# Graph attention: the adjacency laid out receivers last, logical masks over four tiles, edges clamped at zero on GpSimd

## The diff under test

The adjacency is handed to the kernel already transposed and cut into chunks (senders on the partitions, receivers last), so the turning in TensorE and the "no edge" passes of ScalarE and VectorE are gone; each DMA now lands edges as the masks use them, in two buffers of one chunk each. Edges are clamped at zero in place, with a max: for the first chunk on VectorE, for the other seven on GpSimd, in 28 instructions of 4096 bf16 elements a partition. The sign becomes a ReLU of s1 + s2. The masks are made over four sender tiles at a time, 2048 elements a partition: pos as a logical and of the ReLU and the edge, neg as a logical exclusive or of pos and the edge, with two buffers of each. The loops over chunks on GpSimd, SyncE, ScalarE and VectorE are unrolled, and the last head of a chunk has its tail in the first head of the next.

```diff
 def graph_attention(nc, io, keep):
-    QJ = N // 4
-    NP2 = NT // 2
-    STEPS = H * NP2
-    MASKS = 4
-    AHEAD = TPC
+    QUAD = 4
+    QH = NT // QUAD
+    HEADS = NC * H
+    QUADS = HEADS * QH
+    PIECES_ADJ = 4
+    JP = NT // PIECES_ADJ
+    TAIL_AT = {1: (0,), 2: (1,), 3: (2, 3), 4: (4, 5), 5: (6, 7, 8), 6: (9, 10), 7: (11,)}
...
-        nat = m.sb("ga_nat", [P, 4, TPC, QJ], BF16)
-        no_edge = m.sb("ga_no_edge", [P, NT, CH], BF16)
-        identb = m.sb("ga_identb", [P, P], BF16)
+        edge = [m.sb(f"ga_edge{b}", [P, NT, CH], BF16) for b in range(2)]
         s1b = m.sb("ga_s1b", [P, H, CH])
-        sign = m.sb("ga_sign", [P, 2, 2, CH], BF16)
-        pos = m.sb("ga_pos", [P, MASKS, 2, CH], BF16)
-        neg = m.sb("ga_neg", [P, MASKS, 2, CH], BF16)
+        above = [m.sb(f"ga_above{b}", [P, QUAD, CH], BF16) for b in range(2)]
+        pos = m.sb("ga_pos", [P, 2, QUAD, CH], BF16)
+        neg = m.sb("ga_neg", [P, 2, QUAD, CH], BF16)
...
         @block.gpsimd
         def _(pool):
-
-            pool.dma_start(identb[:], io["ident"]).then_inc(cast_in, 16)
-            for q in range(4):
-                pool.dma_start(nat[:, q], io["adj"][0:CH, q * QJ:(q + 1) * QJ].rearrange("(t p) j -> p t j", p=P)).then_inc(adj_in[q], 16)
-            with pool.Fori(1, NC) as c:
-                for q in range(4):
-
-                    pool.wait_ge(turned, c * NP2 + ((q + 1) * (NP2 // 4) - NP2))
-                    src = io["adj"][bass.ds(c * CH, CH), q * QJ:(q + 1) * QJ].rearrange("(t p) j -> p t j", p=P)
-                    pool.dma_start(nat[:, q], src).then_inc(adj_in[q], 16)
+            def clean(c, q):
+                pool.wait_ge(adj_in[c % 2][q], 16 * (c // 2 + 1))
+                piece = edge[c % 2][:, q * JP:(q + 1) * JP, :].rearrange("p j i -> p (j i)")
+                pool.tensor_scalar(piece, piece, 0.0, None, ALU.max).then_inc(edge_ready[c % 2][q], 1)
+
+            for c in range(NC):
+                if c >= 2:
+                    for q in range(PIECES_ADJ):
+                        clean(c - 1, q)
+                for q in range(PIECES_ADJ):
+                    if c >= 2:
+                        pool.wait_ge(neg_done, ((c - 2) * H + H - 1) * QH + (q + 1) * (QH // PIECES_ADJ))
+                    pool.dma_start(edge[c % 2][:, q * JP:(q + 1) * JP, :], io["adj"][c, :, q * JP:(q + 1) * JP, :]).then_inc(adj_in[c % 2][q], 16)
+            for q in range(PIECES_ADJ):
+                clean(NC - 1, q)
...
         @block.tensor
         def _(pe):
-            pe.wait_ge(cast_in, 16)
             with pe.Fori(0, NC) as c:
-                def turn(n):
-
-                    q, k, b = n // (NP2 // 4), n % (NP2 // 4), n % AHEAD
-                    if k == 0:
-                        pe.wait_ge(adj_in[q], c * 16 + 16)
-                    if n >= AHEAD:
-                        pe.wait_ge(no_edge_kept[n % 2], c * (NP2 // 2) + (n - AHEAD) // 2 + 1)
-                    for j in range(2):
-                        for it in range(TPC):
-                            last = pe.transpose(ps_t[b][:, j * CH + it * P:j * CH + (it + 1) * P],
-                                                nat[:, q, it, (2 * k + j) * P:(2 * k + j + 1) * P], identb[:])
-                    last.then_inc(turned, 1)
-
-                pe.wait_ge(sums_read, c * H)
-                for n in range(AHEAD):
-                    turn(n)
                 for h in range(H):
-                    if h == 1:
-                        for b in range(2):
-                            pe.wait_ge(no_edge_kept[b], c * (NP2 // 2) + NP2 // 2)
-                    if h > 1:
-                        pe.wait_ge(sums_read, c * H + (h - 1))
-                    for n in range(NP2):
-                        if h == 0 and n + AHEAD < NP2:
-                            turn(n + AHEAD)
-                        step = h * NP2 + n
-                        for r, (mask, ready, g) in enumerate(((pos, pos_done, keep.ge), (neg, neg_done, keep.gf))):
-                            pe.wait_ge(ready, c * STEPS + (step + 1))
-                            for j in range(2):
-                                jt = 2 * n + j
+                    pe.wait_ge(acc_free, c * H + (h + 1))
+                    for n in range(QH):
+                        for r, (mask, ready, used, g) in enumerate(((pos, pos_done, pos_used, keep.ge), (neg, neg_done, neg_used, keep.gf))):
+                            pe.wait_ge(ready, c * (H * QH) + (h * QH + n + 1))
+                            for j in range(QUAD):
+                                jt = QUAD * n + j
                                 for it in range(TPC):
 
                                     last = pe.matmul(acc[h % 2][:, it * 512 + r * GW:it * 512 + (r + 1) * GW],
-                                                     mask[:, step % MASKS, j, it * P:(it + 1) * P], g[:, jt * H + h, :],
+                                                     mask[:, n % 2, j, it * P:(it + 1) * P], g[:, jt * H + h, :],
                                                      start=jt == 0 and r == 0, stop=jt == NT - 1, skip_group_check=True)
-                        last.then_inc(mask_used, 1)
+                            last.then_inc(used, 1)
...
         @block.scalar
         def _(act):
-            with act.Fori(0, NC) as c:
-                def keep_edges(n):
-
-                    act.wait_ge(turned, c * NP2 + (n + 1))
-                    if n == 0:
-                        act.wait_ge(neg_done, c * STEPS)
-                    act.activation(no_edge[:, 2 * n:2 * n + 2, :], ps_t[n % AHEAD].rearrange("p (j i) -> p j i", j=2), ACT.Relu,
-                                   scale=-1.0, bias=1.0).then_inc(no_edge_kept[0], 1)
-
-                keep_edges(0)
-                for h in range(H):
-                    act.wait_ge(rows_in[h], c * 16 + 16)
-                    for n in range(NP2):
-                        step = h * NP2 + n
-                        act.wait_ge(pos_done, c * STEPS + max(0, step - 1))
-                        for j in range(2):
-                            last = act.activation(sign[:, n % 2, j, :], s1b[:, h, :], ACT.Sign, bias=keep.s2[:, 2 * n + j, h:h + 1])
-                        last.then_inc(signs, 1)
-                        if h == 0 and n % 2 == 0 and n + 2 < NP2:
-                            keep_edges(n + 2)
+            for g in range(HEADS):
+                c, h = g // H, g % H
+                act.wait_ge(rows_in[h], 16 * (c + 1))
+                for n in range(QH):
+                    quad = g * QH + n
+                    if quad >= 2:
+                        act.wait_ge(pos_done, quad - 1)
+                    for j in range(QUAD):
+                        last = act.activation(above[quad % 2][:, j, :], s1b[:, h, :], ACT.Relu, bias=keep.s2[:, QUAD * n + j, h:h + 1])
+                    last.then_inc(above_done, 1)
...
         @block.vector
         def _(dve):
-            with dve.Fori(0, NC) as c:
-                def keep_edges(n):
-                    dve.wait_ge(turned, c * NP2 + (n + 1))
-                    dve.tensor_scalar(no_edge[:, 2 * n:2 * n + 2, :], ps_t[n % AHEAD].rearrange("p (j i) -> p j i", j=2), 0.0, None,
-                                      ALU.is_le).then_inc(no_edge_kept[1], 1)
...
-                def make_pos(step):
-                    n = step % NP2
-                    dve.wait_ge(signs, c * STEPS + (step + 1))
-                    if step < NP2:
-                        dve.wait_ge(no_edge_kept[n % 2], c * (NP2 // 2) + (n // 2 + 1))
-                    dve.wait_ge(mask_used, c * STEPS + max(0, step + 1 - MASKS))
-                    dve.tensor_tensor(flat(pos[:, step % MASKS]), flat(sign[:, n % 2]), flat(no_edge[:, 2 * n:2 * n + 2, :]),
-                                      ALU.is_gt).then_inc(pos_done, 1)
-
-                def make_neg(step):
-                    n = step % NP2
-                    dve.wait_ge(pos_done, c * STEPS + (step + 1))
-                    dve.tensor_tensor(flat(neg[:, step % MASKS]), flat(pos[:, step % MASKS]), flat(no_edge[:, 2 * n:2 * n + 2, :]),
-                                      ALU.is_equal).then_inc(neg_done, 1)
-
-                keep_edges(1)
-                make_pos(0)
-                for h in range(H):
-                    for n in range(NP2):
-                        if h * NP2 + n + 1 < STEPS:
-                            make_pos(h * NP2 + n + 1)
-                        make_neg(h * NP2 + n)
-                        if h == 0 and n % 2 == 1 and n + 2 < NP2:
-                            keep_edges(n + 2)
-                        if h > 0 and n >= TAIL_AT:
-                            tail(h - 1, n - TAIL_AT)
-                for k in range(TAIL):
-                    tail(H - 1, k)
...
+            def flat(tile):
+                return tile.rearrange("p j i -> p (j i)")
+
+            def edges(quad):
+
+                n = quad % QH
+                return flat(edge[quad // (H * QH) % 2][:, QUAD * n:QUAD * (n + 1), :])
+
```

(180 more changed lines are left out.)

## The computation

```python
x = x + gnn(_layernorm(x), adj, W, a)          # x 4096 x 256, adj 4096 x 4096 int32
def gnn(x, adj, W, a):
    Wh = jnp.einsum('nf,hfo->hno', x, W)       # 4 heads of 64
    s1 = jnp.einsum('hno,ho->hn', Wh, a1)
    s2 = jnp.einsum('hno,ho->hn', Wh, a2)
    e = jax.nn.leaky_relu(s1[:, :, None] + s2[:, None, :], 0.2)
    e = jnp.where(adj[None, :, :] > 0, e, NEG_BIG)
    att = jax.nn.softmax(e, axis=-1)
    h_prime = jnp.einsum('hij,hjo->hio', att, Wh)
    return jnp.transpose(h_prime, (1, 0, 2)).reshape(N, H * F_OUT)
...
x = x + ffn(_layernorm(x), ...)                # attention, router, 8 experts: not touched
```

## Baseline

| what | value |
|---|---|
| time, median of 3 | 2816.98 us |
| the profiled execution's own time / its span | 2815.09 us / 2813.4 us |
| first DMA of the adjacency issued | 198.54 us |
| start of the last VectorE operation of the stage | 1088.91 us |
| 286 to 315 us, a stretch inside a chunk (29.00 us): busy | VectorE 29.00, TensorE 28.38 (322 matmuls), ScalarE 25.14, GpSimd 0 us; granted clock 1.00 |
| 140 to 1100 us: "no edge" on VectorE / on ScalarE | 64 of 685 ns / 64 of 1020 ns, mean |
| GpSimd's two-source multiply of 1040 f32, line 313, shortest of 8 | 1917 ns |
| the last adjacency matmuls of a head, seven in a row at 317.80 us | 0.75 us, one of them 0.248 us |

### Its profile

One profiled execution on the slowest core, in us unless ns is written; L12 is line 12 of the kernel. 1 busy time (PEld: TensorE's weight loads), 2 busy tenths in 40 slices (PEclk: granted clock), 3 DMA queues, 4 the chain that ended last, 5 costly groups with the idle time before them and its releaser, 6 DMA issues. The chain is left out here.

```text
span 2813.4 us, 51540 instructions
## 1 busy us (share of the span) xinstructions
PE 2386.1 (85%) x18714; PEld 2009.7 (71%) x18714; DVE 2200.2 (78%) x3980; ACT 1899.7 (68%) x3346; POOL 457.1 (16%) x463
## 2 busy tenths in 40 slices
PE   5609998898898893769999999999977169999997
PEld 3408888898898893656666666666656069999997
DVE  3378898998998997767899898888855347777775
ACT  1238787787797793235788888888856246776675
POOL 0150000000000000001000000000013645554553
PEclk9959999999999997888999999999988579999999
DMA  2016314224134002465222212113122376666663
GB/s 69 1 34 117 69 28 88 55 43 84 43 58 84 27 3 97 128 186 138 73 85 77 75 42 77 45 75 113 54 63 67 142 182 200 214 212 197 202 216 102
DMA packets 122275, 272.06 MB, mean 97 GB/s; under 512 B 27876, under 2 KB 72804, under 8 KB 114340
## 3 DMA queue, kind: packets, MB, share of 16 engines
q0 software_dynamic: 45504, 153.44, 20.6%
q1 hardware_dynamic: 76520, 115.27, 13.4%
HBM read 218.72 MB, written 83.67 MB: 107 GB/s over the span
## 5 line engine op out<-in xcount | busy, mean ns | idle before, releaser
L534 ACT ACTIVATE ga_sign<-ga_s1b,s 128x512 bf16<-128x512 f32 x1024 | 659.9, 712 | 83.2 <-DVE ga_pos L600 82.6
L511 PE MATMUL ga_acc<-ge,ga_pos 128*128 128x195 bf16 x4096 | 436.2, 250 | 25.1 <-DVE ga_pos L600 25.1
L1174 DVE TENSOR_REDUCE sa_mx<-sa_ps_n 128x1 f32<-128x512 f32 (+2 forms) x576 | 369.4, 645 | 107.4 <-PE sa_ps_n L1057 60.6
L511 PE MATMUL ga_acc<-gf,ga_neg 128*128 128x195 bf16 x4096 | 437.3, 249 | 18.3 <-DVE ga_neg L606 17.2
L1158 ACT ACTIVATE sa_ps_s<-sa_ps_s 128x512 f32<-128x512 f32 (+1 forms) x576 | 316.3, 549 | 118.4 <-PE sa_ps_s L1078 94.4
L511 PEld LDWEIGHTS ga_acc<-gf,ga_neg 128*128 128x128 bf16 x4096 | 343.5, 98 | 60.0 <-DVE ga_neg L606 56.8
L600 DVE TENSOR_TENSOR ga_pos<-ga_sign,ga_no_edge 128x1024 bf16<-128x1024 bf16 x512 | 356.5, 698 | 29.7 <-ACT ga_sign L534 21.0
L1197 DVE TENSOR_TENSOR sa_pl<-sa_ps_s,sa_ph 128x512 fp32r<-128x512 f32 (+1 forms) x576 | 365.3, 637 | 10.7 <-ACT sa_ph L1166 9.9
L511 PEld LDWEIGHTS ga_acc<-ge,ga_pos 128*128 128x128 bf16 x4096 | 354.2, 98 | 26.9 <-DVE ga_pos L600 26.3
L606 DVE TENSOR_TENSOR ga_neg<-ga_pos,ga_no_edge 128x1024 bf16<-128x1024 bf16 x512 | 357.3, 698 | 0.0
L1166 ACT ACTIVATE sa_ph<-sa_ps_s 128x512 fp32r<-128x512 f32 (+1 forms) x576 | 323.6, 562 | 16.9
(11 more groups left out here) (311 smaller groups left out, 5082.8 us busy)
## 6 DMA issues: line engine op xcount, KB each, us to landing
sorted_rows<-sa_zeros SPq DMA_DIRECT2D x16, 2120.0 KB, 7.6
ga_nat<-adj POOLq DMA_DIRECT2D x32, 1024.0 KB, 9.4
ga_s1b<-s_rows SPq DMA_DIRECT2D x32, 256.0 KB, 3.4
sa_qa<-q_high SPq DMA_DIRECT2D x64, 128.0 KB, 3.3
va<-pq_va SPq DMA_DIRECT2D x16, 260.0 KB, 5.2
gp_x<-x SPq DMA_DIRECT2D x4, 1024.0 KB, 9.6
ga_xr<-x SPq DMA_DIRECT2D x8, 512.0 KB, 11.6
out<-ga_out SPq DMA_DIRECT2D x8, 512.0 KB, 3.7
```

Source lines behind the costliest of these rows:

```text
L511: last = pe.matmul(acc[h % 2][:, it * 512 + r * GW:it * 512 + (r + 1) * GW], mask[:, step % MASKS, j, it * P:(it + 1) * P], g[:, jt * H + ...
L534: last = act.activation(sign[:, n % 2, j, :], s1b[:, h, :], ACT.Sign, bias=keep.s2[:, 2 * n + j, h:h + 1])
L1174: dve.tensor_reduce(mx[n % 2][:, it, kc:kc + 1], ps_n[f % 2][:, 0:cols], AX.X, ALU.max).then_inc(part_max[f % 2], 1)
```

## Expected

VectorE was taken to bound the stage: gains of 126 us, less some 5 us at the first chunk, against 112 us for 28 GpSimd clamps less perhaps a tenth, net some 20 us. Forecast 2797 us, range 2720 to 2870 us.

## Measured

Run time went up by 4.9%.

With the change the kernel takes 2956.07 us, the median of 4 runs (2953.59 to 2957.1), against 2816.4 us before, which is now the median of four runs. The ratio on record is 1.0486, with a 95% interval of 1.0457 to 1.0515 (the two medians alone give 1.0496). The forecast was 2797 us with a range up to 2870 us, so the time lies on the other side and outside the range. The profiled execution has a span of 2955.3 us. The profiled execution before had 2813.4 us. Nearly all of this difference of 141.9 us lies in the graph attention: it begins in both kernels with the first DMA of the adjacency at about 198 us, and its last VectorE operation starts at 1228.93 us after the change, 140.0 us later than the 1088.91 us of before.

What follows compares the result with a forecast made beforehand.

Steps and rivals of the forecast that it cites:

- the "no edge" passes: Graph attention, VectorE's path: 64 passes at about 0.6 us go away, 38 us less.
- the gain of the rest: VectorE's path without the clamps: 126 us from masks, "no edge" passes and seams, less some 5 us in the first chunk.
- The mechanism: VectorE beside GpSimd in SBUF: an operation with two SBUF inputs waits until GpSimd's instruction ends, 2.965 instead of 1.234 us.
- the size of a clamp: GpSimd's clamp of 4096 elements: about 4 us, from a 512-element fill and a 128-element one-source operation; 7.5 us at two-source pace.
- The loss per clamp: 28 clamps on GpSimd: 4 us each, 112 us, come back on VectorE, less perhaps a tenth.
- longer mask operations: VectorE's masks: 1024 of 0.60 us become 512 of 1.125 us, 38 us less.
- the seams between chunks: Seven seams between chunks of the graph attention: each loses about 7 us, 50 us in all.
- 5 us at the start of the stage: First chunk of the graph attention: it waits for its pieces, some 5 us off the gain.
- the wait for a clamped edge: Rival in the run with all clamps on VectorE: masks following a clamp cost, above 2850 us; no chance given.
- the logical masks or the layout: Rival in the run without clamps: these are slow by themselves, at or above 2816 us; no chance given.
- strongest way to the other side: GpSimd's clamps at the two-source pace: 28 times 7.5 us, 210 us, kernel about 2900 us; slower had 0.28.

## Looking back

### Why the prediction was wrong

**The main cause.** The kernel became slower because each of the 28 clamps on GpSimd keeps VectorE, the engine that bounds the stage, out of its mask operations for 8.4 us in the mean. With the clamps left out the kernel took 2738.45 us, against 2956.07 us with them: 217.6 us, or 7.8 us a clamp. Everything else in the change, taken together, makes the kernel faster, by 79 us. Of the 159 us between the forecast of 2797 us and the result, 117 lie in the clamps (217.6 where the forecast had 101) and 42 in the gain of the rest (79 where it had 121).

**The mechanism was right.** The prediction said that a VectorE operation with two SBUF inputs waits until GpSimd's instruction ends, from a multiply of two SBUF inputs in the kernel before (2.965 us beside GpSimd, 1.234 us alone). In the changed kernel the masks behave nearly so: 1.218 us in the median, up to 9.84 us beside a clamp, though the mask that stands is done 0.65 us before the recorded end of the clamp. 24 fills of the same size in place of the clamps, which write SBUF and read nothing, left every mask at 1.227 us or less, so it is GpSimd's reading that counts. A reduction that reads PSUM kept its 0.96 us though it began 0.43 us into a clamp.

The Trainium skill has the rule in "SBUF — State Buffer", section "Who interferes with whom": a VectorE instruction with two SBUF inputs contends with a GpSimd instruction that reads SBUF, and not with one that only writes it. This case's traces agree on both halves, with 9.84 us beside clamps and 1.227 us beside fills.

**The step that failed: the size of a clamp.** The prediction put 4096 elements at about 4 us, from a fill of 512 elements in 0.538 us and a one-source operation of 128 in 0.372 us, and took the 1.84 ns an element of a two-source multiply, 7.5 us, for the worst case. A clamp takes 10.9 us, 2.66 ns an element. That is its own pace: one of 2048 elements that ran while VectorE did nothing took 5.407 us, 2.64 ns an element. A fill is no measure of an operation that also reads (it takes 3.51 us for 4096 elements), and a one-source operation was not cheaper than a two-source one. The one row of the right kind, 128 elements in 0.372 us, gives 2.9 ns an element if nothing is taken off, and so 11.9 us for 4096. To reach only 4 us, each further element would have to take 0.9 ns, and most of the 0.372 us would have to be a fixed cost, for which the prediction gave no reason.

**The loss per clamp.** The prediction charged VectorE the clamp's duration, less a tenth. The traces show that VectorE loses some 2.5 us less than a clamp lasts, whatever its length, as about two masks get done in its time: 8.4 us of a clamp of 10.9 us, and 3.1 us of one of 5.73 us when GpSimd clamped half of each piece alone. At full length this makes 234.7 us of VectorE's busy time (980.25 against 745.56 us). About 20 us come back, since waits for TensorE that stand open without the clamps (47.2 us) partly fall under them (27.7 us). With clamps of half the length the kernel took 2797.41 us, so the loss fell from 218 to 59 us.

**The gain of the rest.** The prediction reckoned a gain of 126 us from longer mask operations, from the "no edge" passes and from the seams between chunks, less 5 us at the start of the stage; 79 us were measured. The masks came out as reckoned (1.14 us from start to start for 2048 elements, 1.125 in the estimate). The step that failed here is the seams, which were to lose their idle time whole, 50 us. TensorE keeps its loop over chunks, and at each of the seven jumps back it starts late by 3.1 us in the mean (21.8 us), just behind which VectorE waits 3.4 to 6.7 us, 33.8 us in all. With two chunks in the loop's body three of these waits were left and the kernel without clamps took 2716.08 instead of 2738.45 us. The 33.8 us make up most of the 42 us that are missing; no run took out all seven jumps, and the rest was not taken apart. In the kernel before, TensorE's idle time ahead of the turning at the seven seams, 17.0 us, is put down by its trace to VectorE's tail; whether the jump was hidden under that tail is not shown.

**Against the rivals.** It is not the wait for a clamped edge: with all clamps on VectorE, where a clamp of 4096 elements takes 1.22 us, the kernel took 2763.13 us. It is not the logical masks or the layout: without the clamps on GpSimd they are faster than before. The forecast's own strongest way to the other side, a slow clamp, was the right one, but it was named with too short a clamp (7.5 us, and 2900 us for the kernel), and a slower kernel was given a chance of 0.28.

### What to carry to other kernels

Work that is put on GpSimd is not free when it reads SBUF while VectorE, as the engine that bounds the stage, runs operations with two SBUF inputs: here its duration was charged to VectorE, less the two masks (2.5 us) that got through in each clamp. So ask first how long the GpSimd instruction is, from a row of the same kind of operation with nothing taken off for a fixed part, and how many of VectorE's instructions have two SBUF inputs: here a clamp that VectorE does in 1.22 us was given to GpSimd, which took 10.9 us and stopped VectorE for 8.4. And when work is taken out of a seam, look for what the seam had hidden: here the jumps of TensorE's loop came out, with 33.8 us of VectorE's waits behind them.

### What had not been expected of the hardware

- GpSimd's clamp with one source cost 2.64 ns an element alone (2048 bf16 in 5.407 us), and a part of 512 f32 elements took 1.485 us, 2.9 ns each: the 2-byte type brought at most a tenth. A fill of 4096 bf16 took 3.51 us, 0.86 ns each.
- A jump back of TensorE's loop showed as 2.3 to 5.0 us in which the engine waited for nothing that the profile names, and went away with the jump. Without clamps the granted clock was 0.50, the lower of its two levels (1.2 and 2.4 GHz), from 413.5 to 416.3 us, after the engine had stood for 4.32 us: 16 matmuls took 2.79 us there and 1.52 us before it.
- While the clamps held VectorE up, TensorE's granted clock was 0.68 (735 to 767 us), a mean between its two levels, against 0.98 where no clamp ran (1040 to 1220 us); 16 matmuls took 2.79 us after waits of 4 to 7 us for VectorE, and 1.52 us in steady work. What this adds to the loss was not taken apart.
